# The first head's weight transfers, split and interleaved with the token loads of the combine

### What is the reference?

```python
def ffn(x):                                   # 32 experts, 4 sets, groups of 32 tokens
    logits = einsum('bgtd,des->bgtes', grouped, controller) + tie
    perm = (logits == max(logits, over the 32 tokens))
    dispatched = einsum('bgtd,bgtes->bgesd', grouped, perm)
    inner = relu(einsum('bgesd,desf->bgesf', dispatched, f1) + bias)
    intermediate = einsum('bgesf,esfd->bgesd', inner, f2)
    return einsum('bgesd,bgtes->bgtd', intermediate, perm)

def attn(x):                                  # 16 heads
    y = einsum('bnd,hde->bhne', x, Wkqv) + bkqv
    k, q, v = y[..., :D], y[..., D:2*D], y[..., 2*D:]
    A = softmax(where(mask, q @ k.T / sqrt(D), -inf))
    return concat_heads(A @ v) @ Wp + bp

x = x + 0.5 * ffn(layernorm(x))
x = x + attn(layernorm(x))
x = x + 0.5 * ffn(layernorm(x))
```

### What was edited?

`head_weights(e, 0)`, called behind block 7 of the first FFN's combine, is replaced by `first_weights(e, i)` for i = 0 to 7, called behind blocks 4 to 11. Each call moves a quarter (two of eight chunks of 128 rows) of one of the two matrices, the query's in the even calls and the key's in the odd ones. Each stands behind the load of block n + 3 in GpSimd's program. The semaphore counts of the later heads shift by 96, since eight transfers now raise it where two did.

```diff
                 if 1 <= n and n + 3 < 16:
                     load(n + 3)
-                if f == 0 and n == 7:
-
-                    head_weights(e, 0)
+                if f == 0 and 4 <= n < 12:
+
+                    first_weights(e, n - 4)
+
+        def first_weights(e, i):
+
+            e.wait_ge(p_cb, 8)
+            c = 2 * (i // 2)
+            for to, of in [[(wq_sb, wqT)], [(wk_sb, wkT)]][i % 2]:
+                e.dma_start(to[:, 1024 * c: 1024 * (c + 2)].rearrange("p (c i) -> p c i", c=2),
+                            of[0].rearrange("(c p) i -> p c i", p=128)[:, c: c + 2, :]
+                            ).then_inc(s_wqk, 16)
 
         def head_weights(e, h):
-            e.wait_ge(p_cb, 8)
-            if h > 0:
-                e.wait_ge(p_m, 16 * h)
+            e.wait_ge(p_m, 16 * h)
...
             for h in range(H):
-                e.wait_ge(s_wqk, 32 * (h + 1))
+                e.wait_ge(s_wqk, 32 * h + 128)
```

### Where does the old version spend its time?

One profiled execution on the slowest core, in us unless ns is written; L12 is line 12 of the kernel. 1 busy time (PEld: TensorE's weight loads), 2 busy tenths in 40 slices (PEclk: granted clock), 3 DMA queues, 4 the chain that ended last, 5 costly groups with the idle time before them and its releaser, 6 DMA issues.

```text
span 3417.0 us, 57761 instructions; the slowest of 8 cores (3391.8 to 3417.0 us)
## 1 busy us (share of the span) xinstructions
PE 3076.2 (90%) x20688; PEld 1605.9 (47%) x20688; DVE 1524.8 (45%) x3693; ACT 1300.0 (38%) x2305; POOL 360.2 (11%) x495
## 2 busy tenths in 40 slices
PE   4786299999999999999999999999999999978777
PEld 2353145455545554555445454545454555443353
DVE  4566145353535352535353534444353535245455
ACT  2554224242433334333434343434242424333442
POOL 3213210101010100000010101010101010002211
PEclk9798599999999999999999999999999999989899
DMA  3295672707061606252433426150707060023297
GB/s 97 54 139 150 148 108 38 111 8 108 8 105 17 99 14 99 35 81 37 76 59 57 65 47 91 25 94 19 114 4 109 11 105 14 25 56 105 68 149 222
DMA packets 125572, 253.79 MB, mean 74 GB/s; under 512 B 16880, under 2 KB 35952, under 8 KB 125296
## 3 DMA queue, kind: packets, MB, share of 16 engines
q0 software_dynamic: 109968, 205.55, 37.2%
q1 hardware_dynamic: 15328, 44.54, 4.0%
HBM read 396.85 MB, written 25.17 MB: 124 GB/s over the span
## 4 chain that ended last, share of the span: by engine, by line
PE 82%; DMA 6%; DVE 4%; issue 4%; ACT 3%; POOL 1%; SPq 0%; DVEq 0%; ACTq 0%; POOLq 0%
PE psF L871 26%; PE psF L844 26%; PE psF L824 13%; PE psT L794 4%; PE psF L690 3%; DMA xa<-x 2%; PE psO L779 2%; PE psF L855 2%; PE psO L604 2%; ACT PT_sb L1252 2%; PE psF L628 1%; PE psF L659 1%; PE psF L577 1%; DMA xlb<-f 1%; DMA xa<-xs 1%
## 5 line engine op out<-in xcount | busy, mean ns | idle before, releaser
L871 PE MATMUL psF<-ln_fm,Q_sb 128*128 128x512 bf16 (+3 forms) x5120 | 1004.0, 347 | 19.8 <-ACT P_sb L1293 18.7
L844 PE MATMUL psF<-ln_fm,M_sb 128*128 128x512 bf16 x4096 | 886.7, 379 | 0.0
L871 PEld LDWEIGHTS psF<-ln_fm,Q_sb 128*128 128x128 bf16 x5120 | 464.6, 98 | 433.6 <-issue 36.9
L1275 ACT ACTIVATE Q_sb<-psF,u_sb 128x512 bf16<-128x512 f32 x512 | 351.9, 687 | 754.6 <-PE psF L844 514.8
L844 PEld LDWEIGHTS psF<-ln_fm,M_sb 128*128 128x128 bf16 x4096 | 400.5, 98 | 481.6
L1135 DVE TENSOR_REDUCE mxv<-psF 128x1 f32<-128x512 f32 (+2 forms) x234 | 237.6, 1030 | 651.3 <-PE psF L871 650.9
L1293 ACT ACTIVATE P_sb<-psF,nmx 128x1024 bf16<-128x1024 f32 (+7 forms) x384 | 330.2, 863 | 366.6 <-DVE nmx L1150 311.9
L824 PE MATMUL psF<-wk_sb,wq_sb 128*128 128x512 bf16 x2048 | 452.0, 380 | 0.5 <-DVE c_sb L1092 0.5
L1252 ACT ACTIVATE PT_sb<-psT 128x1024 bf16<-128x1024 bf16 (+7 forms) x384 | 297.4, 774 | 363.5 <-PE psT L794 363.5
L524 POOL DMA_DIRECT2D nat<-wkqv x256 | 136.0, 541 | 2006.1 <-DVE nat L1058 2003.9
L824 PEld LDWEIGHTS psF<-wk_sb,wq_sb 128*128 128x128 bf16 x2048 | 197.0, 98 | 232.5 <-issue 2.8
(11 more groups left out here) (89 smaller groups left out, 2069.9 us busy)
## 6 DMA issues: line engine op xcount, KB each, us to landing
nat<-wkqv POOLq DMA_DIRECT2D x256, 256.0 KB, 7.7
wq_sb<-wqT POOLq DMA_DIRECT2D x16, 2048.0 KB, 20.1
wk_sb<-wkT POOLq DMA_DIRECT2D x16, 2048.0 KB, 32.0
f2s<-f POOLq DMA_DIRECT2D x16, 1024.0 KB, 9.8
xs<-xa SPq DMA_DIRECT2D x32, 512.0 KB, 3.5
xa<-x SPq DMA_DIRECT2D x16, 512.0 KB, 3.6
f1s<-f POOLq DMA_DIRECT2D x16, 512.0 KB, 12.8
xlb<-f POOLq DMA_DIRECT2D x16, 512.0 KB, 12.0
```

The source lines that it names most:

```text
L844: i = e.matmul(bank(b), M_sb[:, 1024 * c + 128 * jb: 1024 * c + 128 * (jb + 1)], ln2_fm[:, 2048 * c + 512 * ts: 2048 * c + 512 * (ts + 1)] ...
L871: i = e.matmul(bank(b, kw), Q_sb[:, 2048 * c + 128 * qb: 2048 * c + 128 * (qb + 1)], ln2_fm[:, 2048 * c + 512 * i2: 2048 * c + 512 * i2 + kw],
L1275: e.activation(Q_sb[:, 2048 * jb + 512 * ts: 2048 * jb + 512 * (ts + 1)], bank((FIRST["Q", h] + n) % 6), AF.Identity, bias=u_sb[:, 8 * (h ...
```

### How long did it take before?

| | |
|---|---|
| median of 3 timed runs | 3685.9 us (3433.33, 3728.17, 3685.9) |
| profiled execution | 3418.54 us |
| its span, slowest core | 3417.0 us (cores 3391.8 to 3417.0) |
| granted TensorE clock, mean per core | 0.965 to 0.969 |
| TensorE busy | 3076.2 us (90%) |
| VectorE / ScalarE / GpSimd busy | 45% / 38% / 11% |
| transfers `wq_sb<-wqT`, `wk_sb<-wkT` | 16 each, 2048 KB each |
| transfers `xa<-x` | 16, 512 KB each |

### What was expected?

The prediction took the chain of waits in the first FFN's combine as the bound, with TensorE mostly idle. Its terms, -29.8 + 12 = -18 us, on the median of 3685.9 us gave 3668 us, range 3385 to 3715 us.

### What happened to the run time?

Run time went down by 0.89%.

| | before | after |
|---|---|---|
| timed runs, us | 3433.33, 3728.17, 3685.9, 3427.31 | 3399.58, 3398.01, 3402.59, 3398.78 |
| median, us | 3559.61 | 3399.18 |
| ratio of the runs compared | | 0.9911, 95% interval 0.9887 to 0.9935 |
| span of the slowest core, us | 3417.0 | 3398.0 |

Every ratio in this document leaves out the runs in which the cores of a die ran at a lower granted clock, here the two of before above 3600 us; most of the 160 us between the medians is theirs and is no effect of the change.

A forecast was written before the change was run, and what follows sets the result against it.

The forecast's parts named there:

- What bounds the stretch: In the first FFN's combine a chain of waits sets the end; two weight transfers stretch one load to 34.67 us.
- The removed term, 29.8 us: In the first FFN's combine, the time lost at the load behind the two weight transfers, all removed by the change.
- The term given back, 12 us: In the combine, eight steps with a weight piece each were put at 1 to 2 us, 12 us in all.
- Throughput "under 1 us a pair": In the combine, about 6.9 us of DMA time are free per pair of blocks for two pieces needing 7.5.
- The other cause that the prediction named: In the combine, the second load of a pair comes before its predecessor's piece has drained; no separate size given.
- The net of -18 us: For the whole kernel, the sum of -29.8 us removed in the combine and 12 us given back.
- the 28 us that were called likely: For the whole kernel, the far end of the likely change in time, -8 to -28 us.
- The predicted time of 3668 us: Whole kernel's time after the change, the -18 us set on the median of 3685.9 us.
- The prediction's own other reading, 3400 us: Whole kernel's time after the change if the same difference is set on the profiled execution.
- "The weights land long before the first head asks": At the first head's start, the weights were to have landed long before its matmuls ask for them; no size given.
- The strongest way to the other side: In the combine, each piece delays the chain by 3.7 us plus 0.9 of issue: 37 us, kernel 7 us slower, 3693 us.

### Why was the prediction near in its sum and wrong in its time?

**What bounds the stretch: right.** The prediction said that the combine is a chain of load, add, statistics, normalisation, bias add and next load, and that the weights' two whole transfers stop one load of it for 34.67 us instead of 4.9. The main cause of the measured outcome is that this stop is gone. On core 5, which had that stop, the slowest loads on the chain now take 8.87, 7.06, 6.11 and 5.62 us, the combine takes 93.8 us instead of 114.3 as the mean of the cores, and the first head starts 20.0 us earlier in the trace. The runs show that what stops a load is the bytes issued ahead of it, not the size of one transfer. With all eight pieces issued in a row at the old place the load waited 29.46 us and the ratio to the kernel before was 0.9994 (0.9971 to 1.0017). With two whole transfers at two places two loads waited 15.37 and 16.17 us, and in the one trace the first head came 10.7 us sooner after the first bias add. That it is the shared queue and not only the shared DMA engines rests on the stores of another queue, told below: no run put the loads on a queue of their own.

**The removed term, 29.8 us: right for the core it was read from.** Core 5 has the longest stop of the 8. On all of them the longest load took 28.1 to 34.7 us, 32.0 as a mean, so the mean stop cost 27.1 us.

**The term given back, 12 us: too large.** The prediction put eight pieces at 1 to 2 us each. On core 5 the combine is 21.0 us shorter (94.6 us instead of 115.6), so 8.8 us of the 29.8 came back, of which 8.3 us stand in the chain as longer loads: 4.0, 2.2, 1.3 and 0.8 us over 4.84. As a mean of the cores it is 6.6 us (27.1 less 20.5), about half of the 12 us. With all pieces behind the last token load the combine was 6.0 us shorter than with the change, which agrees. The issue of a piece takes 0.72 us, inside the estimated 0.5 to 0.9.

**Throughput "under 1 us a pair": not borne out.** That reading took a DMA share of 0.45 from a single stretch of 10 us. The mean of 300 to 330 us over the cores of the kernel before is 0.51. Of a pair's 12.5 us it leaves 6.1 us free for two pieces that need 7.5. This estimate is short by 1.4 us a pair, or 5.6 us in four pairs, and after the change the DMA engines are at 0.96 of their time (mean of the cores, 320 to 370 us). So full DMA engines can account for most of the 6.6 us. The other cause that the prediction named, a piece still draining in front of a load, is in the trace too: the pieces of core 5 take 7.8 to 11.3 us to land, and the load that comes 4.3 us after one is held by 4.0 us, while those that come 6.5 to 7.0 us after one are held by 0.8 to 2.2 us. No run separates the two.

**The net of -18 us: near, partly by luck.** The traces give 20.0 us at the first head and 19.3 at the end. As means of the cores both terms were put too large, 29.8 for 27.1 and 12 for 6.6, and the errors partly cancel. The timed ratios give 30 us (22 to 39) in the first comparison and 0.9934 (0.9911 to 0.9956), some 23 us, in a second one. The first lies above the 28 us that were called likely, the second within them.

**The predicted time of 3668 us: wrong, and this is the step that failed.** "On the median of 3685.9 us this gives 3668 us" set a nearly right difference on a wrong base. The three timed runs were 3433.33, 3728.17 and 3685.9 us, so their median is one of the two high ones; the level to start from was that of the lowest and of the profiled execution, 3418.54 us. The kernel took 3399.18 us, 269 us below the forecast. The prediction's own other reading, 3400 us from the profiled execution, met it within 1 us, in part by luck: that execution is 12 us below the 3430.3 us of the two low runs of before, and from these the same -18 us give 3412 us. The same step made the range needlessly wide: 3385 to 3715 us, of which the four runs after fill 3398.01 to 3402.59.

**"The weights land long before the first head asks": right.** On core 5 the first head began at 408.6 us, behind the transfer of the key bias, which took 13.78 us to land; the last piece was issued at 366.07 us, and no transfer of the key weights took over 10.7 us. How much room there is shows when all pieces go behind the last token load. Then the combine is 6.0 us shorter than with the change, yet the first matmul waits for the last piece and comes 115.6 us after the first bias add, where it comes after 115.2 us with the change.

**The strongest way to the other side**, each piece delaying the chain by its whole 3.7 us and 0.9 of issue, 37 us in all, didn't come about. On core 5 8.8 us did: the chain comes to the next load 5 to 8 us after the one before, and a good part of a piece drains beside the compute in that time.

### What carries over to other kernels?

A prefetch that isn't urgent, put in one lump on the queue that feeds a latency-bound loop, stopped the loop here for as long as its bytes took (29.8 us); look in the chain of waits for one load that is many times its siblings' length, and for what was issued on the same queue just ahead of it. Splitting alone didn't help: put each piece behind a load of the loop, small enough to drain before the next one, and check by the DMA share, as a mean over several stretches and all cores and not from one row, that the idle time is enough for the bytes. When runs of one kernel differ by 8%, don't add a difference to their median: first find the level at which the lowest runs and the profiled execution agree.

### What did the runs show of the hardware?

The stop belongs mostly to the queue. While a load of x on GpSimd's queue stood for 34.67 us behind the weights, the two stores on SyncE's queue that were issued in 335 to 350 us landed in 8.6 and 10.3 us, slowed from 3.4 but not stopped. These are the landing times by line of the kernel before, core 5, first in 290 to 330 us and then in 335 to 350 us:

```profile
DMA to landing us min/median/max: 3.1/3.4/3.5
...
DMA to landing us min/median/max: 8.6/9.5/10.3
```

The Trainium skill, page "DMA: Bandwidth & Descriptors", section "Queues, rings and completion order", says that each DMA engine takes turns between the queues it has work for, a packet at a time; the trace agrees, with 10.3 us at most for a store and 34.67 us for a load of the same 512 KB. The same page of the Trainium skill, section "Two DMAs through the same engine are not ordered", says that within one queue of one DMA engine descriptors start in order. That agrees with the load that took 29.46 us behind eight small pieces, against 34.67 us behind two large ones.
